# Tile tables in five pieces, tile loads ahead of shared stores, gate rows and last weights moved, in a two-layer adaLN kernel with a mixture of experts

## The chip, the cores and the metric

The kernel runs on one core of a Trainium2 chip. The time is that of one execution on the device in microseconds; the median of several runs counts. The trace comes from one execution under the hardware profiler; its times are microseconds from the start of the span.

## What is computed

Two layers over x of 8 x 256 tokens with 256 features, in float32. Each layer has an attention and a feed-forward part with adaptive layer norm (shift, scale and gate per batch). The change touches only the feed-forward part of the second layer, a mixture of 16 experts with a shared expert:

```python
scores = softmax(x @ gate_w.T)
topk_w, topk_ids = lax.top_k(scores, 6)
topk_w = topk_w / (topk_w.sum(-1, keepdims=True) + 1e-20)
combine = einsum('tk,tke->te', topk_w, one_hot(topk_ids, 16))
for e in range(16):                       # a scan in the reference
    out += combine[:, e, None] * swiglu(x, w13[e], w2[e])
out = out + swiglu(x, sw13, sw2)          # the shared expert
x = x + gb * out                          # gb: the gate row of the batch
```

There are 2048 tokens, each with 6 experts, inner width 176 (shared: 352).

## The kernel before

The work of each engine is written out by hand in one program per engine, with semaphores between them; an engine runs its program strictly in order. The two layers are staged over the 8 batches. While the last batches go through the first layer, their predecessors go through the second layer's attention and routing, and their normalized rows are kept in the DRAM tensor rows_kept and sent, six copies a token, to the places of their experts in the DRAM tensor expert_rows. The sends are indirect DMAs that POOL issues (send, from L676, twelve a batch); the last batch's twelve are the last.

Then comes one loop over steps q, the same in the programs of TensorE (from L2064), ScalarE (from L1029) and VectorE (from L1533). Steps 0 to 31 are the shared expert: 16 tiles of 128 tokens, two steps (two halves of the inner width) each. Steps 32 to 143 are 112 routed tiles of 128 rows of one expert each, one step each; the routed tile i has step 32 + i. The work of a tile is spread over several steps: at step q

- TensorE transposes the rows of the tile of step q + 2 (xT, L2038), multiplies gate and up for q + 1 (L1979), transposes hid of q (L2010) and multiplies down for q - 1 (L1979);
- ScalarE splits off the high part of x for q + 2 (L1009), takes the tanh for q + 1 (L978), the high part of hid for q (L986), and copies the result of q - 1 (tile_y, L1001) to shared_y (after every second shared step) or tile_y;
- VectorE makes the low part of x for q + 2 (hT_ffn_low, L1530), the weights and indices of a routed tile (L1524, L1525), the gate for q + 1 (L1341 to L1348), and the low part of hid for q (L1356, L1358).

Between these, lists name other work at a step, by batch and kind: SH_PE, SH_DVE and SH_ACT (from L477) hold the routing of the last two batches and, for VectorE at step 17, place and tables of the last batch. Tables (L1420) counts each expert's tiles and makes tile_table, from which SP takes the row and TensorE the expert of each routed tile; onehot (L1446) makes the table of tile against expert that weight (L1518) uses. Both run as one piece at step 17.

The expert weights are 32 halves, converted one half at a step. ScalarE makes the high part of a half (L1012), VectorE the low part (L1366). Halves 10 to 31 come at steps 6 to 27. The halves 0 to 9 are last: their raw data can be loaded only when what lies in their places is done with, the shared weights in places 0 to 3, and the token rows of the routing in places 4 to 9. At step 33 ScalarE waits for that and issues both loads (L1047 to L1055); at steps 36 to 45 (LAST_AT) it converts one of these halves each, behind a wait for both loads. TensorE waits for all halves at step 47.

SP issues the loads of the tiles and the stores of shared_y in one written order: the load of shared tile u, then the store of shared tile u - 3 (L586, L599). After the table is ready it issues the loads of routed tiles 0 to 3, with the stores of the last three shared tiles between them (L615 to L620), then eight loads of gate rows (gate_rows_all, L623, used only at the end of the kernel), then the other routed tiles' loads. A tile's load (L603 to L613) reads the table, waits for the place among four to be free, and is issued. POOL adds each routed tile's result into ffn_sums with an indirect DMA that accumulates (L760); the two sums take turns, and each scatter waits for the one two before it:

```python
po.wait_ge(added[i % 2], 16 * (i // 2))
po.indirect_dma_start(acc[i % 2][:, :], ..., YS[:, i % 4, :], None, compute_op=ALU.add)
```

At the end SP loads the sums, and VectorE adds them, multiplies by the gate rows and adds to x.

Of the kernel before, what the change touches and what calls it, by code (L numbers as in the profile page):

```python
# [21 lines left out]
ALU = mybir.AluOpType  # L22
# [3 lines left out]
P = 128  # L26
NB = 8
# [3 lines left out]
TT = T // P  # L31
# [6 lines left out]
TOPK = 6  # L38
# [3 lines left out]
SHH = 4  # L42
# [88 lines left out]
def spread(ap, axis, n):  # L131

    shape = list(ap.shape)
    shape[axis] = n
    return ap.to_broadcast(shape)
# [54 lines left out]
def adaln_two_layers(nc, x, consts, routeb, routef, padrows, cT, wmod, wq, wk, wv, wo, w13, w2, wk1, wv1, bcol1, wo1,  # L190
                     bo1, gate, moe, gate_rows, hs, xs, acc, out):
    ctx = ExitStack()
    with ctx:
# [260 lines left out]
        def before(jf):  # L454
# [26 lines left out]
                  4: [("max", B7), ("route2", B6)], 5: [("softmax", B7)], 6: [("place", B6)], 10: [("wo", B7), ("wo_add", B7), ("mean2", B7)],  # L481
                  11: [("norm2", B7)], 13: [("max2", B7)], 14: [("route", B7)], 15: [("route2", B7)], 17: [("place", B7), ("tables", B7)]}
        SH_ACT = {-1: [("modulate2", B6)], 0: [("modulate", B7)], 1: [("exp2", B6)], 2: [("kv", B7)], 3: [("row", B6)], 4: [("v", B7)],
# [8 lines left out]

        LAST_AT = list(range(4, 4 + LATE_AT))
        LAST_USED = 15
# [5 lines left out]
        def _(sp):  # L500
# [114 lines left out]
            for i in range(4):  # L615
                load_tile(i)
                if i < 3:
                    y = NTT - 3 + i
                    sp.wait_ge(s["y1_done"], y + 1)
                    sp.dma_start(acc[0][y * P:(y + 1) * P, :], YB[y % 2][:, :]).then_inc(sh_stored[y % 2], 16)  # L620
            sp.wait_ge(s["onehot"], 1)
            for b in range(NB):
                sp.dma_start(GBALL[:, b, :], spread(gate_rows[1, b:b + 1, 1, :], 0, P)).then_inc(gates_stored, 16)  # L623
            for i in range(4, NT):
                load_tile(i)
            for par in range(2):
                sp.wait_ge(added[par], 16 * (NT // 2))
# [137 lines left out]
        def _(act):  # L765
# [245 lines left out]
            def high_half(n):  # L1011
                nc.scalar.activation(WALL[:, n, 0, :], raw_half(n), ACT.Copy).then_inc(late_high, 1)  # L1012
# [16 lines left out]
            for q in range(-2, NSH + NT + 1):  # L1029
                if q + 2 < NSH and q % 2 == 0:  # L1030
                    x_high((q + 2) // 2)
                if NSH <= q + 2 < NSH + NT:
                    x_high(tile_of(q + 2))
                if 0 <= q + 1 < NSH + NT:
                    tile_tanh(q + 1)
                if 0 <= q < NSH + NT:
                    tile_high(q)
                if 0 <= q - 1 and (q - 1 >= NSH or q % 2 == 0):
                    tile_y(tile_of(q - 1))
                for what, b in SH_ACT.get(q, ()):  # L1040
                    chain(what, b)
                n = late_at(q)
                if n is not None:
                    lot = max(i for i, (lo, _) in enumerate(LOTS) if lo <= n)
                    act.wait_ge(ld_late[lot], 16)
                    high_half(n)
                if q == NSH + 1:  # L1047
                    act.wait_ge(s["low"], G0 + NSH)
                    act.wait_ge(s["down_used"], G0 + NSH)
                    for par in range(2):  # L1050
                        act.wait_ge(sent[par], 16 * TT * TOPK * (NB // 2))
                        act.wait_ge(kept[par], 16 * (NB // 2))
                    for n in (1, 0):
                        lo, hi = RAWS[n]
                        act.dma_start(RAW[n][:, :, 1, :], moe[:, lo:hi, :]).then_inc(ld_last, 16)  # L1055
                if q - NSH in LAST_AT:
                    act.wait_ge(ld_last, 32)
                    high_half(LATE_AT - 1 - LAST_AT.index(q - NSH))


        @block.vector
        def _(dve):
# [357 lines left out]
            def tables(st):  # L1420
# [6 lines left out]
                lt = RFL[:, F_LT - off:F_LT - off + EXP * EXP].rearrange("p (e f) -> p e f", e=EXP)  # L1427
                col = RFL[:, F_COL - off:F_COL - off + 1]
                tiles, ends, starts, done = (TE[:, i, :] for i in range(4))
# [4 lines left out]
                st(dve, dve.tensor_reduce(ends, CMP[:, :, :], AX.X, ALU.add))  # L1434
                st(dve, dve.tensor_tensor(starts, ends, tiles, ALU.subtract))
                st(dve, dve.tensor_scalar(done, ends, col, None, ALU.is_le))
                st(dve, dve.tensor_reduce(TS[:, 0:1], done, AX.X, ALU.add))
# [7 lines left out]

            def onehot(st):  # L1446


                at = spread(RFL[:, 0:NT].rearrange("p (i a) -> p i a", a=1), 2, EXP)
                ends, starts = (spread(TE[:, i:i + 1, :], 1, NT) for i in (1, 2))  # L1450
                st(dve, dve.tensor_tensor(OH[:, :, :], at, starts, ALU.is_ge))
                st(dve, dve.tensor_tensor(OHT, at, ends, ALU.is_ge))
                dve.tensor_tensor(OH[:, :, :], OH[:, :, :], OHT, ALU.subtract).then_inc(s["onehot"], 1)
                dve.wait_ge(s["onehot"], 1)

            def chain(what, b):
# [44 lines left out]
                if what == "tables":  # L1501
                    tables(order)
                    onehot(order)

# [643 lines left out]
```

## Time and profile before

| | |
|---|---|
| median of 3 runs | 1155.79 us (1142.73 to 1159.71) |
| profiled execution, its own time | 1149.41 us |
| its span | 1147.7 us |
| TensorE busy | 946.2 us (82%) |
| VectorE busy | 697.0 us (61%) |
| ScalarE busy | 456.6 us (40%) |
| GpSimd (POOL) busy | 454.5 us (40%) |
| DMA | 129.01 MB, mean 112 GB/s |

The profile names engines PE (TensorE), PEld (its weight load), DVE (VectorE), ACT (ScalarE), POOL (GpSimd) and SP (SyncE); SPq, ACTq and POOLq are the queues on which they issue DMAs. A busy share is an average over stages with different limits, so a stage is read from its own stretch of the timeline. In a timeline row stand the start, the length, the engine, the line of the kernel, the operation, what it writes from what it reads, the count, and in brackets how long the engine stood idle before and what ended that.

### The profile page before, as it was taken

Reading aid. Unit: us, or ns where it says so; the run is one execution under the profiler, and the core shown is the slowest. Engines: PE = TensorE matmul, PEld = TensorE weight load, DVE = VectorE, ACT = ScalarE, POOL = GpSimd, SP = SyncE. Lnnn points to the kernel's source line nnn. Section 1 sums busy time; section 2 is a strip of 40 time slices with the busy share of each in tenths; the row PEclk is TensorE's granted clock in tenths of the full one; section 3 lists DMA queues with packets and bytes.
Section 4 is the critical chain, followed back from the end, with each engine's and each line's share of the span. In section 5 each row is a group of like instructions: output and inputs, shape, how many; then the busy total and the mean of one; then the engine's idle time right before and its main releaser. Section 6 shows DMA issues by size and latency. Waiting matters only on the chain. (4 is left out here: it accounts for less than half of the span.)

```text
span 1147.7 us, 21153 instructions
## 1 busy us (share of the span) xinstructions
PE 946.2 (82%) x6577; PEld 747.5 (65%) x6577; DVE 697.0 (61%) x2192; ACT 456.6 (40%) x1120; POOL 454.5 (40%) x479
## 2 busy tenths in 40 slices
PE   5769739759899899889889988786959999999970
PEld 2326626636757667657657668685958989889860
DVE  3753805724856746756747745588738766666645
ACT  2323214234354343253353434353636555455530
POOL 0412114122243442461451444543126566666660
PEclk9758959969989968889789898797989999999995
DMA  9940952930000000010110101652265666666657
GB/s 364 366 159 28 321 202 70 315 129 1 7 25 32 33 31 26 33 42 15 49 35 13 45 31 58 232 210 82 84 210 107 116 118 125 114 117 125 119 80 227
DMA packets 68665, 129.01 MB, mean 112 GB/s; under 512 B 7984, under 2 KB 58928, under 8 KB 67136
## 3 DMA queue, kind: packets, MB, share of 16 engines
q1 hardware_dynamic: 40352, 48.60, 13.7%
q0 software_dynamic: 20736, 28.85, 13.1%
q10 hardware_dynamic: 7472, 50.22, 12.8%
q8 instruction: 59, 0.97, 0.3%
q14 instruction: 46, 0.38, 0.1%
HBM read 91.95 MB, written 75.42 MB: 146 GB/s over the span
## 5 line engine op out<-in xcount | busy, mean ns | idle before, releaser
L760 POOL DMA_INDIRECT ffn_sums<-tile_y,tile_index x112 | 174.9, 1562 | 137.4 <-ACT tile_y L1001 109.2
L1979 PE MATMUL psum<-moe_weights,hT_ffn_high 128*128 (+1 forms) x576 | 134.6, 357 | 18.1 <-DVE hT_ffn_low L1530 17.8
L1235 DVE TENSOR_REDUCE minus_max<-psum 128x2 f32<-128x512 f32 (+1 forms) x192 | 119.1, 682 | 34.6 <-PE psum L1831 27.1
L657 POOL TENSOR_TENSOR hid_low<-hid,hid_high 128x256 fp32r<-128x256 f32 x64 | 46.8, 732 | 221.2 <-ACT hid_high L812 221.2
L716 POOL TENSOR_SCALAR_AFFINE_SELECT probs<-probs 128x512 f32<-128x512 f32 x128 | 82.1, 655 | 96.2 <-ACT probs L942 72.1
L686 POOL DMA_INDIRECT expert_rows<-token_rows,places x96 | 99.3, 1034 | 50.7 <-DVE places L1418 26.4
L1979 PEld LDWEIGHTS psum<-moe_weights,hT_ffn_high 128*128 128x128 f32 x576 | 93.5, 195 | 25.5 <-issue 19.7
L942 ACT ACTIVATE probs<-psum 128x1024 f32<-128x1024 f32 x64 | 65.6, 1025 | 111.4 <-PE psum L1899 111.3
L1979 PE MATMUL psum<-moe_weights,hid_high 88*128 (+1 forms) x576 | 106.2, 308 | 0.3 <-DVE hid_low L1358 0.3
L1530 DVE TENSOR_TENSOR hT_ffn_low<-psum,hT_ffn_high 128x256 fp32r<-128x256 f32 x128 | 54.1, 422 | 81.2 <-ACT hT_ffn_high L1009 80.9
L1899 PE MATMUL psum<-q_stack,k_stack 26*128 26x512 f32 x128 | 56.3, 524 | 55.9 <-issue 37.2
L1309 DVE COPY ctx_raw<-psum 128x256 f32<-128x256 f32 x64 | 27.0, 422 | 111.4 <-PE psum L1886 111.2
L1001 ACT ACTIVATE tile_y<-psum 128x256 f32<-128x256 f32 x112 | 43.1, 385 | 94.8 <-DMA ffn_sums<-tile_y,tile_index 85.6
L1979 PEld LDWEIGHTS psum<-moe_weights,hid_high 88*128 88x128 f32 x576 | 79.9, 195 | 0.9 <-issue 0.7
L1979 PE MATMUL psum<-moe_weights,hT_ffn_low 128*128 (+1 forms) x288 | 71.5, 330 | 0.0
L1899 PEld LDWEIGHTS psum<-q_stack,k_stack 26*128 26x128 f32 x128 | 22.8, 221 | 72.8 <-issue 47.0
L2038 PE MATMUL psum<-ident,tile_rows 128*128 128x128 f32 x256 | 52.5, 287 | 18.2 <-DMA tile_rows<-expert_rows 9.5
L978 ACT ACTIVATE hid<-psum 128x176 f32<-128x176 f32 x144 | 45.8, 318 | 53.6 <-PE psum L1979 51.9
L1584 PE MATMUL psum<-hT_ffn_high,w_high 128*128 128x256 f32 x256 | 61.8, 326 | 5.0 <-ACT hT_ffn_high L799 2.7
L1826 PE MATMUL psum<-mask_bf,ident_bf 128*128 128x256 bf16 (+1 forms) x192 | 46.2, 324 | 17.7 <-DVE minus_max L1235 16.3
L986 ACT ACTIVATE hid_high<-psum 88x256 fp32r<-88x256 f32 x144 | 54.9, 382 | 12.5 <-PE psum L2010 11.9
L1979 PE MATMUL psum<-moe_weights,hid_low 88*128 (+1 forms) x288 | 58.8, 286 | 0.0
(264 smaller groups left out, 2281.0 us busy)
## 6 DMA issues: line engine op xcount, KB each, us to landing
expert_rows<-in_padrows ACTq DMA_DIRECT2D x8, 4608.0 KB, 32.7
tile_rows<-expert_rows SPq DMA_DIRECT2D x112, 144.0 KB, 2.3
acc_rows<-ffn_sums SPq DMA_DIRECT2D x16, 256.0 KB, 6.0
moe_raw<-in_moe ACTq DMA_DIRECT2D x3, 1216.0 KB, 11.7
moe_raw<-in_moe ACTq DMA_DIRECT2D x2, 1824.0 KB, 14.0
setup_area<-in_wmod SPq DMA_DIRECT2D x2, 1536.0 KB, 12.8
moe_raw<-in_moe ACTq DMA_DIRECT2D x1, 2432.0 KB, 26.3
ffn_sums<-in_padrows ACTq DMA_DIRECT2D x1, 2048.0 KB, 31.4
```

Source lines behind the costliest of these rows:

```text
L657: po.tensor_tensor(HL[i][:, :], HB[i][:, :], HH[i][:, :].bitcast(F32), ALU.subtract)\
L686: po.indirect_dma_start(xs[:, :], bass.IndirectOffsetOnAxis(ap=IDX[par][:, tt, k:k + 1], axis=0), HR[:, par, tt, :], None).then_inc(sent[p ...
L716: po.affine_select(out=pr, in_=pr, compare_op=ALU.is_ge, fill=0.0, base=0, pattern=[[0, REP], [1, P]], channel_multiplier=-1).then_inc(s[" ...
L760: po.indirect_dma_start(acc[i % 2][:, :], bass.IndirectOffsetOnAxis(ap=IX[:, i:i + 1], axis=0), YS[:, i % 4, :], None, compute_op=ALU.add) ...
L942: nc.scalar.activation(PR[g % 2][:, 0:4 * T], SPA, ACT.Exp, scale=SC0).then_inc(s["exp_done"], 1)
L986: nc.scalar.activation(HH[q % 3][0:HK, :], BK[h_bank(q)][0:HK, 0:T], ACT.Copy, scale=0.5 if q < NSH else 1.0).then_inc(s["high"], 1)
L1235: dve.tensor_reduce(to, B_MAX[gg].rearrange("p (r t) -> p r t", r=REP if u == 0 else 2), AX.X, ALU.max, negate=True).then_inc(s["max_done" ...
L1530: dve.tensor_tensor(HFL[:, u % 2, :], BK[a_bank(u)][:, 0:D], HFH[:, u % 2, :].bitcast(F32), ALU.subtract)\
L1584: ins = mm(out, w[wi], m[mi], start=first, stop=last)
L1899: ins = mm(SPA[:, i * 512:(i + 1) * 512], KST[R, c, 0:P], QST[R, c, 2 * i:2 * i + 2, :], start=True, stop=True)
L1979: ins = mm(out, x(k, xs_), w(k, ws), start=(first and n == 0), stop=(last and n == 5), skip_group_check=True)
L2038: ins = nc.tensor.transpose(BK[a_bank(u)][:, k * P:(k + 1) * P], XT[:, u % 4, k * P:(k + 1) * P], ident)
```

## The change

- Tables is cut in two (tables at step 17, tables2 at step 18), and onehot in three (from_start at step 19, past_end at 21, onehot at 23). The instructions are the same.
- SP issues the loads of routed tiles 0 to 3 one after another, and the stores of the last three shared tiles after them.
- The eight loads of gate rows are issued one each behind the loads of routed tiles 24, 32, ... 80.
- The raw data of halves 4 to 9 are loaded by ScalarE at step 22 (NSH - 10), behind a wait for all sends and kept rows; those of halves 0 to 3 at step 33 as before. Halves 9 to 4 are converted at steps 28 to 33, halves 3 to 0 at steps 39 to 42.

```diff
-                  11: ..., 17: [("place", B7), ("tables", B7)]}
+                  11: ..., 17: [("place", B7), ("tables", B7)], 18: [("tables2", B7)],
+                  19: [("from_start", B7)], 21: [("past_end", B7)], 23: [("onehot", B7)]}
...
-        LAST_AT = list(range(4, 4 + LATE_AT))
+        LAST_AT = [-4, -3, -2, -1, 0, 1, 7, 8, 9, 10]
...
             for i in range(4):
                 load_tile(i)
-                if i < 3:
-                    y = NTT - 3 + i
-                    sp.wait_ge(s["y1_done"], y + 1)
-                    sp.dma_start(acc[0][y * P:(y + 1) * P, :], YB[y % 2][:, :]).then_inc(sh_stored[y % 2], 16)
-            sp.wait_ge(s["onehot"], 1)
-            for b in range(NB):
-                sp.dma_start(GBALL[:, b, :], spread(gate_rows[1, b:b + 1, 1, :], 0, P)).then_inc(gates_stored, 16)
+            for y in range(NTT - 3, NTT):
+                sp.wait_ge(s["y1_done"], y + 1)
+                sp.dma_start(acc[0][y * P:(y + 1) * P, :], YB[y % 2][:, :]).then_inc(sh_stored[y % 2], 16)
             for i in range(4, NT):
                 load_tile(i)
+                if i % 8 == 0 and i // 8 - 3 in range(NB):
+                    b = i // 8 - 3
+                    if b == 0:
+                        sp.wait_ge(s["onehot"], 1)
+                    sp.dma_start(GBALL[:, b, :], spread(gate_rows[1, b:b + 1, 1, :], 0, P)).then_inc(gates_stored, 16)
...
+                if q == NSH - 10:
+                    for par in range(2):
+                        act.wait_ge(sent[par], 16 * TT * TOPK * (NB // 2))
+                        act.wait_ge(kept[par], 16 * (NB // 2))
+                    act.dma_start(RAW[1][:, :, 1, :], moe[:, SHH:LATE_AT, :]).then_inc(ld_last, 16)
                 if q == NSH + 1:
                     act.wait_ge(s["low"], G0 + NSH)
                     act.wait_ge(s["down_used"], G0 + NSH)
-                    for par in range(2):
-                        act.wait_ge(sent[par], 16 * TT * TOPK * (NB // 2))
-                        act.wait_ge(kept[par], 16 * (NB // 2))
-                    for n in (1, 0):
-                        lo, hi = RAWS[n]
-                        act.dma_start(RAW[n][:, :, 1, :], moe[:, lo:hi, :]).then_inc(ld_last, 16)
+                    act.dma_start(RAW[0][:, :, 1, :], moe[:, 0:SHH, :]).then_inc(ld_last, 16)
                 if q - NSH in LAST_AT:
-                    act.wait_ge(ld_last, 32)
-                    high_half(LATE_AT - 1 - LAST_AT.index(q - NSH))
+                    n = LATE_AT - 1 - LAST_AT.index(q - NSH)
+                    act.wait_ge(ld_last, 16 if n >= SHH else 32)
+                    high_half(n)
...
-            def onehot(st):
+            def onehot(st, n):
...
-                st(dve, dve.tensor_tensor(OH[:, :, :], at, starts, ALU.is_ge))
-                st(dve, dve.tensor_tensor(OHT, at, ends, ALU.is_ge))
-                dve.tensor_tensor(OH[:, :, :], OH[:, :, :], OHT, ALU.subtract).then_inc(s["onehot"], 1)
-                dve.wait_ge(s["onehot"], 1)
+                if n == 0:
+                    st(dve, dve.tensor_tensor(OH[:, :, :], at, starts, ALU.is_ge))
+                if n == 1:
+                    st(dve, dve.tensor_tensor(OHT, at, ends, ALU.is_ge))
+                if n == 2:
+                    dve.tensor_tensor(OH[:, :, :], OH[:, :, :], OHT, ALU.subtract).then_inc(s["onehot"], 1)
+                    dve.wait_ge(s["onehot"], 1)
```

## Rows read from the trace of the kernel before

**Rows 1.** The page's chain that ended last, by engine and line.

```profile
DMA ffn_sums<-tile_y,tile_index 16%; PE psum L1979 7%; ACT tile_y L1001 2%; DMA moe_raw<-in_moe 1%; PE psum L1584 1%; PE psum L2038 1%; PE psum L2010 1%; DMA tile_rows<-rows_kept 1%; DVE acc_rows L1557 0%; DVE residual L1558 0%; DVE acc_rows L1555 0%; DMA tile_rows<-expert_rows 0%; DVE moe_weights L1366 0%; DMA acc_rows<-ffn_sums 0%; PE psum L1571 0%
```

**Rows 2.** Timeline of POOL, the scatters i = 0, 5, 19 and 111.

```profile
845.00 1.62 POOL L760 DMA_INDIRECT ffn_sums<-tile_y,tile_index  x1 [36.70 <-ACT tile_y L1001]
...
865.83 2.12 POOL L760 DMA_INDIRECT ffn_sums<-tile_y,tile_index  x1 [2.99 <-ACT tile_y L1001]
...
902.17 1.55 POOL L760 DMA_INDIRECT ffn_sums<-tile_y,tile_index  x1 [1.49 <-ACT tile_y L1001]
...
1119.04 1.55 POOL L760 DMA_INDIRECT ffn_sums<-tile_y,tile_index  x1 [1.06 <-DMA ffn_sums<-tile_y,tile_index]
```

**Rows 3.** Timeline of PE, steps 19 (gate and up), 28, 30, 33, 38.

```profile
800.57 1.51 PE L1979 MATMUL psum<-moe_weights,hT_ffn_high 128*128 128x352 f32 x4 [9.26 <-DVE hT_ffn_low L1530]
...
821.72 0.38 PE L2038 MATMUL psum<-ident,tile_rows 128*128 128x128 f32 x2
...
826.04 0.44 PE L2038 MATMUL psum<-ident,tile_rows 128*128 128x128 f32 x2
...
839.66 0.69 PE L2038 MATMUL psum<-ident,tile_rows 128*128 128x128 f32 x2 [3.70 <-DMA tile_rows<-expert_rows]
...
860.95 1.43 PE L1979 MATMUL psum<-moe_weights,hT_ffn_high 128*128 x4 [4.34 <-DVE hT_ffn_low L1530]
```

**Rows 4.** Timeline of DVE, step 17 to the start of step 24.

```profile
790.25 0.42 DVE L1430 TENSOR_TENSOR tile_y<-psum,route_tables 128x256 f32<-128x256 f32 x1
...
794.06 2.02 DVE L1451 TENSOR_TENSOR tile_onehot<-route_tables,tile_ends 128x1792 bf16<-128x1792 f32 x1
...
798.17 1.09 DVE L1453 TENSOR_TENSOR tile_onehot<-tile_onehot,tile_y 128x1792 bf16<-128x1792 bf16 x1
799.29 0.80 DVE L1366 TENSOR_TENSOR moe_weights<-moe_raw,moe_weights 128x608 fp32r<-128x608 f32 x1
800.01 0.41 DVE L1530 TENSOR_TENSOR hT_ffn_low<-psum,hT_ffn_high 128x256 fp32r<-128x256 f32 x1
...
801.29 0.78 DVE L1366 TENSOR_TENSOR moe_weights<-moe_raw,moe_weights 128x608 fp32r<-128x608 f32 x1
...
815.02 0.41 DVE L1530 TENSOR_TENSOR hT_ffn_low<-psum,hT_ffn_high 128x256 fp32r<-128x256 f32 x1
```

**Rows 5.** Timeline of SP's queue, the last shared store and what follows.

```profile
836.42 0.32 SPq L620 DMA_DIRECT2D ffn_sums<-shared_y  x1
837.48 0.35 SPq L613 DMA_DIRECT2D tile_rows<-expert_rows  x1
837.88 3.76 SPq L623 DMA_DIRECT2D gate_rows_all<-gate_rows  x8
```

**Rows 6.** Timeline of ACT, steps 33 and 36.

```profile
843.86 0.38 ACT L1001 ACTIVATE tile_y<-psum 128x256 f32<-128x256 f32 x1 [0.90 <-PE psum L1979]
844.07 0.97 ACTq L1055 DMA_DIRECT2D moe_raw<-in_moe  x2
...
858.83 0.71 ACT L1012 ACTIVATE moe_weights<-moe_raw 128x608 fp32r<-128x608 f32 x1 [4.21 <-DMA moe_raw<-in_moe]
```

**Rows 7.** Windows: us, busy PE, PEld, DVE, ACT, POOL, PEclk, DMA share, GB/s.

```profile
804.00:805.00 1.00, 1.00 (x6) 1.00 (x6) 0.89 (x2) 0.27 (x2) 0.70 (x2) 0.50 0.31 120
```

**Rows 8.** DMA queue 0 in 809 to 809.5 and 809.5 to 810: packets, MB, share.

```profile
q0 software_dynamic: 28, 0.08, 50.0%
...
q0 software_dynamic: 6, 0.00, 0.5%
```

**Rows 9.** Timeline of POOL, one of the last batch's twelve sends.

```profile
794.41 2.49 POOL L686 DMA_INDIRECT expert_rows<-token_rows,places  x1 [0.30 <-issue]
```

**Rows 10.** DMA issues, count, KB, us to landing: page, 843.2 to 844.5, 846 to 848.

```profile
tile_rows<-expert_rows SPq DMA_DIRECT2D x112, 144.0 KB, 2.3
...
moe_raw<-in_moe ACTq DMA_DIRECT2D x1, 1824.0 KB, 9.8
...
tile_rows<-expert_rows SPq DMA_DIRECT2D x2, 144.0 KB, 7.6
```

More of the change, by code:

```diff
@@ L481, in adaln_two_layers @@
                   4: [("max", B7), ("route2", B6)], 5: [("softmax", B7)], 6: [("place", B6)], 10: [("wo", B7), ("wo_add", B7), ("mean2", B7)],
-                  11: [("norm2", B7)], 13: [("max2", B7)], 14: [("route", B7)], 15: [("route2", B7)], 17: [("place", B7), ("tables", B7)]}
+                  11: [("norm2", B7)], 13: [("max2", B7)], 14: [("route", B7)], 15: [("route2", B7)], 17: [("place", B7), ("tables", B7)], 18: [("tables2", B7)],
+                  19: [("from_start", B7)], 21: [("past_end", B7)], 23: [("onehot", B7)]}
         SH_ACT = {-1: [("modulate2", B6)], 0: [("modulate", B7)], 1: [("exp2", B6)], 2: [("kv", B7)], 3: [("row", B6)], 4: [("v", B7)],
@@ L1427, in tables @@
                 lt = RFL[:, F_LT - off:F_LT - off + EXP * EXP].rearrange("p (e f) -> p e f", e=EXP)
-                col = RFL[:, F_COL - off:F_COL - off + 1]
                 tiles, ends, starts, done = (TE[:, i, :] for i in range(4))
@@ L1435, in tables, with tables2 @@
                 st(dve, dve.tensor_tensor(starts, ends, tiles, ALU.subtract))
+            def tables2(st):
+                off = F_ROW
+                col = RFL[:, F_COL - off:F_COL - off + 1]
+                tiles, ends, starts, done = (TE[:, i, :] for i in range(4))
                 st(dve, dve.tensor_scalar(done, ends, col, None, ALU.is_le))
@@ L1502, in chain @@
                     tables(order)
-                    onehot(order)
+                if what == "tables2":
+                    tables2(order)
+                if what in ("from_start", "past_end", "onehot"):
+                    onehot(order, ("from_start", "past_end", "onehot").index(what))
             start0(0)
```

## The prediction

> **What bounds the kernel now.** I read the chain that ended last first. Its largest piece is the indirect DMA that adds a finished tile into ffn_sums, 16% of the span [rows 1]: the last third of the kernel is paced by these scatters, each waiting for the scatter two before it. So I read their times next [rows 2]. The first begins at 845.00, the sixth (i = 5) at 865.83, the twentieth (i = 19) at 902.17, the last (i = 111) at 1119.04. From i = 19 to the end that is 216.87 us for 92 tiles, 2.36 us each; from i = 5 to 19 it is 36.34 us for 14, 2.60 each; from i = 0 to 5 it is 20.83 us for 5, 4.17 each. Thus the end is the start of the scatters, plus 111 paces, plus whatever the first tiles lose over the pace. The change can pay in two ways: the scatters start earlier, or the first ones stand less.
>
> What stands before and between them I read in TensorE's timeline [rows 3]. It stood 9.26 us before 800.57, for VectorE; 3.70 before the fourth routed tile's transpose at 839.66, for that tile's load; 4.34 before 860.95, for VectorE, behind ScalarE. At the first, VectorE was building the tile tables from 790.25 to 799.29 [rows 4]. At the second, SP issued the load at 837.48 only after the last shared store (836.42), which waits for the last shared result [rows 5]. At the third, ScalarE waited 4.21 us for the last raw weights, asked for at 844.07 [rows 6]. After the first stall the granted clock was 0.50, the lower of the two levels, 1.2 GHz [rows 7].
>
> **The change part by part.** All sums go by the profiled execution (span 1147.7, its own time 1149.41); the median of the three runs is 6.4 us above that, and I put the gain on the median.
>
> *Tables in five pieces.* Nothing is removed: 9.04 us of VectorE work stay (790.25 to 799.29), and the same steps hold them. An even step of the loop costs VectorE 2.00 us (from one weight half at 799.29 to the next at 801.29), of which the half takes 0.72 and the low part of x 0.41; an odd step lacks the 0.41. The two remaining gate-and-low groups are thus about 0.9 [rows 4]. From 790.25 to the low part of x that opens step 24 VectorE has 9.04, seven halves (5.0), three even rests (3.9) and three odd rests (2.7): 20.6, so 810.9 if it never waits. Before, this instruction ran at 815.02 [rows 4]. The pieces therefore give at most 4.1 us, not 9.26: VectorE has little free time in these steps, and a piece costs nearly its own length. The tile numbers that SP and TensorE wait for now come with the second piece near 796, the one-hot table near 812.5; the first routed transpose is at 826.04 [rows 3], so nobody is late for them.
>
> *First half of the last weights at step 22.* This adds a wait: at the end of step 22 ScalarE waits until every routed row has been sent and kept. Behind it in ScalarE's order stand, in step 23, the tanh for step 24, the high part of hid and a weight half; VectorE's gate waits for the tanh, TensorE's transpose of hid for the gate. The rows' last bytes leave between 809 and 809.5, and only six empty packets follow in the next half microsecond [rows 8], so the wait ends near 809.6. By the count above ScalarE gets there between 806 and 809. Two DMA issues took 0.97 [rows 6], one takes 0.5; the tanh some 0.4, like the copy of 0.38 [rows 6]; VectorE then has the gate and low group 0.9, the last piece 1.12 (798.17 to 799.29) and a half 0.72 [rows 4]. So step 24 opens at 809.6 + 0.5 + 0.4 + 0.9 + 1.1 + 0.7 = 813.2: the gain of both edits together is 815.0 - 813.2 = 1.8 us. Bounds: 4.1 if the sends end earlier, -3.0 if they end 4.8 later.
>
> Why they could end later: one send that began beside the first long table instruction took 2.49 us [rows 9]. The Trainium skill (SBUF — State Buffer, SBUF: two separate sides) says that VectorE and GpSimd share a port pair that one of them holds for a whole instruction, also against a VectorE instruction with two SBUF inputs; the row agrees for the long one. By that rule the weight halves, which have two such inputs, would hold the sends too, as a rival below counts it. I take no such delay, since the same number of long table instructions meets the sends as before.
>
> The transfer (1824 KB) took 9.8 us when issued together with the other [rows 10]. From 810 it lands near 820; its first use is step 28 on ScalarE, near 822.5. Nothing waits. The load of the last shared tile, issued near 813.7 beside it, may take up to the 7.6 us that a tile load took beside such a transfer [rows 10], and would land at 821.3, when the transpose (821.72 before [rows 3], 819.9 now) needs it: cost 0 to 1.4, and I take 0.3, since half of that traffic was the other transfer. The Trainium skill (DMA: Bandwidth & Descriptors, Queues, rings and completion order) has the engines turn between queues packet by packet, by which this load would hardly be late; the 7.6 us speak against it.
>
> *Tile loads ahead of the stores; the other weights last.* Before, the first routed transpose was at 826.04 and the fourth at 839.66: 13.6 us for three steps. Two steps just before took 4.32 (821.72 to 826.04) [rows 3], so I count 2.3 a step, with the moved weight halves in them. Loads 0 to 3 now follow each other 1.06 us apart (836.42 to 837.48 with a store between [rows 5]) and are there. Steps 30 to 33 end at 826.04 + 9.2 = 835.24, and the first scatter follows 1.1 later, as 845.00 follows the copy at 843.86 [rows 2, 6]: 836.35 against 845.00, a gain of 8.65 on top of the 1.8.
>
> The next wait: load 4 still stands behind the last shared store, which needs step 32, done at 832.94. Copy 0.4, store, 1.06 to the load: 834.5; landing 2.3 later (the median of all 112 [rows 10]), 836.8; needed at 835.24. TensorE stands 1.6 us. So i = 1 scatters at 836.35 + 2.3 + 1.6 = 840.25, i = 2 at 842.55, i = 3 a pair of paces (4.7) after i = 1 at 844.95, i = 5 at 849.65. The second transfer (1216 KB), issued at step 33 beside the first two scatters and loads 5 to 7, may cost 0 to 2; I take 0.7, so i = 5 comes at 850.35 instead of 865.83: a gain of 15.5, the 8.65 in it, on top of the 1.8. ScalarE's 4.21 us wait is in this sum and gone: its data is needed at step 39, 13 us after the issue.
>
> *From i = 5 to 19* the scatters can hold the later pace: 14 times 2.36 is 33.0 instead of 36.34. Whether the 2.60 came from what is removed I can't tell; 0 to 3.3, I take 1.7.
>
> *Gate rows.* Eight loads of 128 KB leave the place between loads 3 and 4 (3.76 us of SP [rows 5], in the 15.5) and fall among the scatters, one in eight tiles. SP has time there. Each may hold a scatter under way by 0 to the 0.47 that SP needs for one; I take 0.2 each, 1.6.
>
> Sum: 1.8 - 0.3 + 15.5 + 1.7 - 1.6 = 17.1 us. 1155.8 - 17.1 = 1138.7.
>
> **The rivals.** *All goes well.* The sends end early (4.1 instead of 1.8), the pace is 2.36 from i = 5 (3.3 instead of 1.7), gate loads and transfers cost nothing (1.6 + 0.3 + 0.7): 17.1 + 2.3 + 1.6 + 2.6 = 23.6 us, 1132.2. For it: each term lies within its bounds. Against: all must hold.
>
> *ScalarE is held longer at step 22.* If each of the six weight halves of steps 17 to 22 held the sends for its 0.80 us [rows 4], they would end 4.8 later, and the 1.8 would become -3.0: a gain of 12.3, 1143.5. For it: the 2.49 row [rows 9]. Against: halves ran beside sends before, too.
>
> *The scatters were not waiting for what is removed.* If the first 19 need their 57.17 us (845.00 to 902.17) anyway, only the earlier start counts: 8.65 + 1.8 - 0.3 - 1.6 = 8.6, 1147.2. Against: the standing times of TensorE add up to what the first five lose.
>
> *The gate loads cost more than the rest brings, and the kernel becomes slower.* They now lie in the stretch where each scatter waits for an earlier one, and a delay of both chains is never won back. Beside large traffic a tile load took 7.6 instead of 2.3 [rows 10]; if each gate load held the scatters by such 5.3 us, 42.4 would be lost: 1155.8 - 18.7 + 42.4 = 1179.5. From 18.7 / 8 = 2.3 us each the gain is gone. Against: 128 KB is a twenty-fourth of that traffic.
>
> **How the numbers follow.** Chances: the forecast 0.55; all well 0.20; ScalarE held 0.12; early scatters unchanged 0.10; gate loads 0.03. More than 2% (which a measurement of this kernel can about tell from no change) is 23.1 us: all well reaches it, and the forecast's own spread a little: faster 0.25, slower 0.03, the rest 0.72. The range goes from a little under the best case (the runs of before lie between 1142.73 and 1159.71, so the median itself is uncertain downward) to the two lesser cases: 1127 to 1148.
>
> **What would show it.** Right: TensorE's one stall of 9 us is gone, with some of about 2 us in steps 19 to 24; ScalarE stands at step 22 until about 809.6; step 24 opens near 813; the first scatter is near 834.9, i = 5 near 848.9, i = 19 near 883; one stall of about 2 us before the fifth routed transpose; none for weights. Wrong: a longer wait of ScalarE at step 22 or 28, a scatter pace above 2.36 around the gate loads, or the stall of the tables gone without a trace.

## The result and the profile after

The change made the kernel faster, by less than half of what was forecast: 1146.37 us (median of 20 runs, 1138.93 to 1155.88) against 1154.46 (20 runs of before, 1142.73 to 1161.77) with a ratio of 0.9941 and the interval 0.9912 to 0.9969. The medians are 8.1 us apart; the ratio leaves out executions more than 1.5% above the fastest of their kernel (three of before) and gives 6.8 us of 1154.5, where the sum had 17.1. The profiled execution of after took 1145.07 us, its span 1143.3.

The chain that ended last, on the page of after, answers to [rows 1]:

```profile
DMA ffn_sums<-tile_y,tile_index 17%; PE psum L1993 6%; ACT tile_y L1003 2%; PE psum L1598 1%; DMA tile_rows<-rows_kept 1%; PE psum L2052 1%; PE psum L2024 1%; DVE moe_weights L1369 1%; DMA tile_rows<-expert_rows 1%; DVE acc_rows L1571 0%; DVE residual L1572 0%; DVE acc_rows L1569 0%; DMA acc_rows<-ffn_sums 0%; PE psum L1585 0%; PE psum L1657 0%
```

The load of the last weights (moe_raw) is no longer in this line; the scatters' own DMA has grown from 16% to 17%. The scatters i = 0, 1, 2, 5, 19 and 111 in POOL's timeline of after, for [rows 2]:

```profile
834.73 1.62 POOL L762 DMA_INDIRECT ffn_sums<-tile_y,tile_index  x1 [26.69 <-ACT tile_y L1003]
838.62 1.57 POOL L762 DMA_INDIRECT ffn_sums<-tile_y,tile_index  x1 [2.27 <-issue]
844.92 1.55 POOL L762 DMA_INDIRECT ffn_sums<-tile_y,tile_index  x1 [4.72 <-ACT tile_y L1003]
...
852.71 1.55 POOL L762 DMA_INDIRECT ffn_sums<-tile_y,tile_index  x1 [0.30 <-issue]
...
889.66 1.55 POOL L762 DMA_INDIRECT ffn_sums<-tile_y,tile_index  x1 [1.18 <-ACT tile_y L1003]
...
1114.27 1.55 POOL L762 DMA_INDIRECT ffn_sums<-tile_y,tile_index  x1 [1.01 <-DMA ffn_sums<-tile_y,tile_index]
```

Against [rows 2] the first scatter is 10.3 us earlier, i = 5 is 13.1, i = 19 is 12.5, the last only 4.8. What the start won is given back, most of it behind i = 19. TensorE's timeline of after, for [rows 3]: step 19, step 24, and the fifth and sixth routed transposes.

```profile
800.49 1.51 PE L1993 MATMUL psum<-moe_weights,hT_ffn_high 128*128 128x352 f32 x4 [2.00 <-DVE hT_ffn_low L1544]
...
814.32 0.88 PE L1993 MATMUL psum<-moe_weights,hT_ffn_high 128*128 128x352 f32 x4 [1.06 <-DVE hT_ffn_low L1544]
...
835.08 0.44 PE L2052 MATMUL psum<-ident,tile_rows 128*128 128x128 f32 x2 [1.52 <-DMA tile_rows<-expert_rows]
...
839.86 0.54 PE L2052 MATMUL psum<-ident,tile_rows 128*128 128x128 f32 x2 [2.41 <-DMA tile_rows<-expert_rows]
```

The 9.26 us are gone, with stalls of 1 to 2 us in their place. The stall at the fifth transpose is there as forecast (1.52); the 2.41 at the sixth was not in the sum, and the granted clock fell to 0.52 behind it. This is the view of windows of after (columns as in [rows 7]):

```profile
840.00:842.00 2.00, 2.00 (x9) 1.90 (x9) 0.58 (x4) 0.38 (x1) 0.20 (x1) 0.52 1.11 254
```

Why tile 5 was late stands in SP's queue, in ScalarE's queue and in the chain of waits (start, length, what), all of after:

```profile
832.94 1.50 SPq L614 DMA_DIRECT2D tile_rows<-expert_rows  x2
```

```profile
833.65 0.37 ACTq L1057 DMA_DIRECT2D moe_raw<-in_moe  x1
```

```profile
834.09 5.73 DMA tile_rows<-expert_rows
```

The first of these rows holds loads 4 and 5, the second the weight transfer of step 33. Load 5 was on its way from 834.09, 0.4 us behind that transfer. It took 5.73 us, where the median of all tile loads was 2.3 [rows 10].

Step 24 opened and ScalarE's new wait ended where these rows of after (VectorE, then ScalarE) stand:

```profile
813.76 0.42 DVE L1544 TENSOR_TENSOR hT_ffn_low<-psum,hT_ffn_high 128x256 fp32r<-128x256 f32 x1
```

```profile
810.15 0.38 ACTq L1053 DMA_DIRECT2D moe_raw<-in_moe  x1
810.62 0.32 ACT L980 ACTIVATE hid<-psum 128x176 f32<-128x176 f32 x1 [2.39 <-PE psum L1993]
```

### The profile page after: what moved, and what is told of

Same layout as the page of the kernel before. It is cut to its first block and busy times, and to the rows that moved or that the text cites. A ratio compares the mean times of both kernels' runs of the same rounds, so it can differ in the third digit from the quotient of the medians.

```text
span 1143.3 us, 21156 instructions
## 1 busy us (share of the span) xinstructions
PE 946.3 (83%) x6577; PEld 745.1 (65%) x6577; DVE 695.8 (61%) x2192; ACT 454.9 (40%) x1120; POOL 454.3 (40%) x479
## 5 line engine op out<-in xcount | busy, mean ns | idle before, releaser
L1993 PEld LDWEIGHTS psum<-moe_weights,hT_ffn_high 128*128 128x128 f32 x576 | 93.1, 194 | 24.3 <-issue 18.5
L988 ACT ACTIVATE hid_high<-psum 88x256 fp32r<-88x256 f32 x144 | 55.0, 382 | 13.7 <-PE psum L2024 13.3
L2024 PE MATMUL psum<-ident,hid 128*88 128x128 f32 x288 | 55.9, 276 | 3.1 <-DVE hid_low L1359 2.8
## 6 DMA issues: line engine op xcount, KB each, us to landing
setup_area<-in_wmod SPq DMA_DIRECT2D x2, 1536.0 KB, 12.5
```

Of the source, the lines that this page charges most:

```text
L988: nc.scalar.activation(HH[q % 3][0:HK, :], BK[h_bank(q)][0:HK, 0:T], ACT.Copy, scale=0.5 if q < NSH else 1.0).then_inc(s["high"], 1)
L1993: ins = mm(out, x(k, xs_), w(k, ws), start=(first and n == 0), stop=(last and n == 5), skip_group_check=True)
L2024: ins = nc.tensor.transpose(BK[h_bank(q)][0:HK, k * P:(k + 1) * P], HB[q % 3][:, k * HK:(k + 1) * HK], ident)
```

## The experiments

The time at which the last batch's place table is written (places, a VectorE instruction just before the tables) varied between 783.3 and 798.4 us over these profiles, for reasons upstream of the change. So I read every profile from that instruction on. The table gives, in us: where step 24 opens, where scatters i = 0 and i = 111 begin, and how long the stretches between scatters took. The last column belongs to the eight places i = 14, 22, ... 70, beside which SP issues the gate loads (it runs some ten tiles ahead of the scatters). At each place I take the longer of two stretches, from scatter i to i + 2 and from i + 1 to i + 3, and the column is the sum of the eight.

```
kernel                 step 24  i=0   0-5   5-19  5-111  i=111  pairs
before                   24.9   54.8  20.8  36.3  253.2  328.9   40.3
r1_before                23.7   53.3  18.6  36.8  259.0  330.9   41.6
after                    24.1   45.1  18.0  36.9  261.6  324.6   46.6
r2_after                 24.1   45.3  16.9  37.0  258.2  320.5   45.7
e1_gates_early           24.4   49.2  18.2  35.9  255.1  322.5   40.0
e2_gates_x4              24.1   45.1  17.6  39.4  301.1  363.8   76.6
e3_weights_35            24.3   47.6  16.2  35.4  258.6  322.5   46.5
e4_before_gates          24.8   53.6  20.6  37.3  261.8  335.9   45.8
e5_wait_24               22.1   43.3  15.7  36.4  261.3  320.3   47.2
e6_one_piece             24.8   46.9  15.4  36.9  263.2  325.4   46.3
e7_loads_6               23.8   46.4  13.7  36.5  257.7  317.8   41.4
e8_loads_6_wait_24       21.2   43.4  13.9  36.2  256.9  314.3   40.7
e9_loads_6_only          24.1   45.3  13.8  36.9  264.0  323.1   49.7
e10_small_transfer       23.9   46.4  13.1  36.5  261.2  320.7   47.6
```

**The gate loads.** First run: after, with the eight loads behind the loads of tiles 0 to 3 and out of the scatters.

```diff
+            sp.wait_ge(s["onehot"], 1)
+            for b in range(NB):
+                sp.dma_start(GBALL[:, b, :], spread(gate_rows[1, b:b + 1, 1, :], 0, P)).then_inc(gates_stored, 16)
             for y in range(NTT - 3, NTT):
...
-                if i % 8 == 0 and i // 8 - 3 in range(NB):
```

> The changed kernel with one edit: the eight loads of gate rows stand behind the loads of routed tiles 0 to 3 and ahead of the last three shared stores, where SP waits anyway. Theory (each gate load among the scatters holds a pair of scatters by about 1 us, some 8 us in all): the pairs that were slow every eighth tile (i = 14, 22, 30, ... 62) are no slower than the others, the pace from i = 19 to 83 falls from 2.44 to about 2.36 us, and the time falls by about 7 us against the changed kernel: a ratio to the kernel before of about 0.988. Rival (the scatters' pace is what it is, and the slow pairs come from elsewhere): pace and time stay, ratio 0.994.

It took 1140.54 us, ratio to before 0.9894 (0.9838 to 0.9951); after has 0.9941, so the edit brings 0.0047, 5.4 us, though the two intervals overlap. The stretch i = 5 to 111 shrank from 261.6 (258.2 in the second profile) to 255.1, and the pairs from 46 to 40, as the theory expected. The first scatter came 4 us later (49.2 against 45.2), for two reasons. In ScalarE's timeline of e1 the copy of a shared result waited 2.29 us for a shared store, since the eight loads now stand ahead of the last stores.

```profile
829.59 0.38 ACT L1001 ACTIVATE shared_y<-psum 128x256 f32<-128x256 f32 x1 [2.29 <-DMA ffn_sums<-shared_y]
```

The other is TensorE's clock. These are windows of e1, of e3 below and of after, each of 4 us from about 24 us after places:

```profile
807.50:811.50 4.00, 3.73 (x15) 3.35 (x15) 3.02 (x9) 1.91 (x5) 0.00 (x0) 0.50 1.01 366
```

```profile
815.00:819.00 4.00, 3.63 (x15) 3.25 (x15) 2.94 (x8) 1.81 (x5) 0.00 (x0) 0.50 1.04 379
```

```profile
814.00:818.00 4.00, 3.68 (x27) 3.66 (x28) 3.83 (x10) 2.15 (x7) 0.00 (x0) 1.00 0.91 327
```

In e1 and e3 the granted clock is 0.50, the lower level, behind stalls of TensorE of 1.92 and 2.70 us at step 23; in after it is 1.00, behind one of 1.59. The only edit of e3 comes later, and its first scatter is 2.4 us late all the same, so this part isn't owed to the gate loads.

Second run: the opposite, three further copies of each gate row into a tensor of DRAM that nothing reads, behind each gate load.

```diff
+                    for c in range(3):
+                        sp.dma_start(spare[c, b], spread(gate_rows[1, b:b + 1, 1, :], 0, P)).then_inc(gates_stored, 16)
```

> The changed kernel with three further copies of each gate row, of the same size, into a spare DRAM tensor that nothing reads, behind each of the eight gate loads. Theory (gate loads hold the scatters, about 1 us each): the slow pairs stay at the same tiles and grow by 2 to 4 us each, the time grows by 15 to 30 us, ratio 1.007 to 1.02. Rival (they are harmless): the same pairs, ratio 0.994.

1185.86 us, ratio 1.0298 (1.024 to 1.0355), more than the 15 to 30 us expected: 24 copies cost 41 us (the last scatter, 322.55 in the mean of the two profiles of after, to 363.8), 1.7 each. A scatter shows it. These are scatters i = 30 to 33 of e1, of after and of e2 in POOL's timeline; in the latter two a gate load is issued between them.

```profile
912.65 1.55 POOL L760 DMA_INDIRECT ffn_sums<-tile_y,tile_index  x1 [1.03 <-ACT tile_y L1001]
914.64 1.55 POOL L760 DMA_INDIRECT ffn_sums<-tile_y,tile_index  x1 [0.44 <-ACT tile_y L1001]
917.18 1.55 POOL L760 DMA_INDIRECT ffn_sums<-tile_y,tile_index  x1 [0.99 <-ACT tile_y L1001]
919.22 1.55 POOL L760 DMA_INDIRECT ffn_sums<-tile_y,tile_index  x1 [0.49 <-ACT tile_y L1001]
```

```profile
916.47 1.55 POOL L762 DMA_INDIRECT ffn_sums<-tile_y,tile_index  x1 [1.22 <-ACT tile_y L1003]
918.32 1.55 POOL L762 DMA_INDIRECT ffn_sums<-tile_y,tile_index  x1 [0.30 <-ACT tile_y L1003]
921.95 1.55 POOL L762 DMA_INDIRECT ffn_sums<-tile_y,tile_index  x1 [2.08 <-ACT tile_y L1003]
923.81 1.55 POOL L762 DMA_INDIRECT ffn_sums<-tile_y,tile_index  x1 [0.30 <-ACT tile_y L1003]
```

```profile
925.41 1.55 POOL L764 DMA_INDIRECT ffn_sums<-tile_y,tile_index  x1 [0.40 <-ACT tile_y L1005]
927.92 1.55 POOL L764 DMA_INDIRECT ffn_sums<-tile_y,tile_index  x1 [0.96 <-ACT tile_y L1005]
931.32 1.55 POOL L764 DMA_INDIRECT ffn_sums<-tile_y,tile_index  x1 [1.86 <-ACT tile_y L1005]
938.74 1.55 POOL L764 DMA_INDIRECT ffn_sums<-tile_y,tile_index  x1 [5.87 <-ACT tile_y L1005]
```

From i = 30 to 32 it is 4.53 us in e1, 5.48 in after and 5.91 in e2, and from 31 to 33 it is 4.58, 5.49 and 10.82. SP's queue has the loads at the place, in after and in e2:

```profile
917.28 0.34 SPq L614 DMA_DIRECT2D tile_rows<-expert_rows  x1
917.67 0.43 SPq L627 DMA_DIRECT2D gate_rows_all<-gate_rows  x1
919.10 0.34 SPq L614 DMA_DIRECT2D tile_rows<-expert_rows  x1
```

```profile
926.61 0.43 SPq L627 DMA_DIRECT2D gate_rows_all<-gate_rows  x1
927.09 1.79 SPq L629 DMA_DIRECT2D spare_rows<-gate_rows  x3
```

The reading "<-ACT tile_y" isn't the cause: ScalarE runs ahead and had made the copies for these scatters 5 to 12 us before. But it shows the cause, since its copy of tile i + 4 waits for the DMA of scatter i, as scatter i + 2 does. These are ScalarE's copies of tile 34 in e1, of tile 34 in after and of tile 35 in e2:

```profile
916.50 0.39 ACT L1001 ACTIVATE tile_y<-psum 128x256 f32<-128x256 f32 x1 [1.25 <-DMA ffn_sums<-tile_y,tile_index]
```

```profile
921.28 0.38 ACT L1003 ACTIVATE tile_y<-psum 128x256 f32<-128x256 f32 x1 [2.11 <-DMA ffn_sums<-tile_y,tile_index]
```

```profile
938.06 0.38 ACT L1005 ACTIVATE tile_y<-psum 128x256 f32<-128x256 f32 x1 [6.29 <-DMA ffn_sums<-tile_y,tile_index]
```

So the DMA of scatter 30 was done some 3.9 us after POOL began it in e1 (912.65 to 916.50) and 4.8 in after (916.47 to 921.28), and that of scatter 31 in e2 after 10.1 (927.92 to 938.06): it is the scatter's own DMA that takes longer beside the loads. The other way in which a gate load could hold the scatters, by making the tile load behind it late, is not seen in after: from 890 to 1000 us TensorE waits for no tile load.

Third run: before, with nothing changed but the gate loads, which go where after has them.

```diff
-            sp.wait_ge(s["onehot"], 1)
-            for b in range(NB):
-                sp.dma_start(GBALL[:, b, :], ...).then_inc(gates_stored, 16)
             for i in range(4, NT):
                 load_tile(i)
+                if i % 8 == 0 and i // 8 - 3 in range(NB):
...
```

> The kernel before with only the gate loads moved to the places behind tiles 24 to 80. Theory: SP issues the load of tile 4 about 3.7 us earlier, which wins at most the 1.5 us for which TensorE stood there, since the weights hold step 36 anyway; the scatters lose about 8 us after i = 14: ratio 1.004 to 1.007. Rival (harmless among the scatters): ratio 0.998 to 1.0.

Slower than before, as the theory expected: 1157.11 us, ratio 1.0049 (1.0019 to 1.0079), 5.7 us. With this the cost of the gate loads is shown from both sides. Over all profiles, i = 5 to 111 took 261.2 us in the mean of the eight with the loads among the scatters (258.2 to 264.0; e2 left out) and 256.4 in that of the five without (253.2 to 259.0). The pairs took 46.9 (45.7 to 49.7) against 40.8 (40.0 to 41.6). That is 4.9 to 6.1 us for eight loads, 0.6 to 0.8 each.

**The second weight transfer.** After, with that transfer two steps later:

```diff
-                if q == NSH + 1:
+                if q == NSH + 3:
```

> The changed kernel with one edit: the second weight transfer is issued at step 35 instead of 33. Theory (issued at step 33 it runs beside the loads of tiles 4 and 5, and tile 5's landing of 5.7 us makes TensorE stand 2.4 us and drops its clock): TensorE does not stand before the sixth routed transpose, scatter i = 2 begins 6.3 us or less after i = 0 instead of 10.2, and some of the 4 us come back, 1 to 4 us, ratio 0.991 to 0.993. Rival (the transfer costs the same wherever it lies, since the scatters then are beside it): scatter i = 5 is where it was, near 852.7, ratio 0.994.

1144.77 us, ratio 0.996 (0.9922 to 0.9997): no difference to after can be seen. The stall at the sixth routed transpose is gone; the one at the fifth is left in TensorE's timeline:

```profile
839.03 0.44 PE L2052 MATMUL psum<-ident,tile_rows 128*128 128x128 f32 x2 [1.56 <-DMA tile_rows<-expert_rows]
```

But POOL's timeline of e3 now has the delay at the scatter i = 3, by the DMA of an earlier scatter:

```profile
844.69 1.55 POOL L762 DMA_INDIRECT ffn_sums<-tile_y,tile_index  x1 [0.53 <-issue]
850.05 1.55 POOL L762 DMA_INDIRECT ffn_sums<-tile_y,tile_index  x1 [3.81 <-DMA ffn_sums<-tile_y,tile_index]
```

So in these two profiles the transfer delays the small DMA that lies beside it, tile load or scatter, and moving it two steps moves the delay: scatter i = 5 begins 63.8 us after places, where after has 63.1 and 62.2. The rival came true. Of these 63.8 us some 2.4 are the late start by the lower clock, so a gain of that size could hide in them. Next, after with the transfer cut to 38 of its 608 columns, and the conversion of these four halves, at steps 39 to 42, with it; the rest of the halves is left out of the product:

```diff
-                    act.dma_start(RAW[0][:, :, 1, :], moe[:, 0:SHH, :]).then_inc(ld_last, 16)
+                    act.dma_start(RAW[0][:, :, 1, 0:38], moe[:, 0:SHH, 0:38]).then_inc(ld_last, 16)
```

> The changed kernel with the second weight transfer cut from 608 to 38 columns (1216 to 76 KB), and only these columns converted; the rest of the four halves keeps other weights, so this part of the experts' product is left out. Theory (the transfer beside loads 4 to 7 and the first scatters costs about 4 us): TensorE stands before the fifth routed transpose (1.5 us, the store) and hardly before the sixth, the sixth scatter begins 58 to 60 us after the places (63.1 in the changed kernel). Rival (the transfer is harmless, the store alone makes the loads late): 62 to 63.

One execution: 1141.23 us. The scatters 0 to 5 took 13.1 us, against 18.0 and 16.9 in the two profiles of after (mean 17.45): by this one profile the transfer costs 4.4 us there. TensorE's timeline of e10 has the stall at the fifth transpose and none at the sixth:

```profile
836.05 0.44 PE L2054 MATMUL psum<-ident,tile_rows 128*128 128x128 f32 x2 [1.54 <-DMA tile_rows<-expert_rows]
```

Then after, with loads 4 and 5 ahead of the last shared store, so that they are issued before that transfer:

```diff
             for y in range(NTT - 3, NTT):
+                if y == NTT - 1:
+                    load_tile(4)
+                    load_tile(5)
...
-            for i in range(4, NT):
+            for i in range(6, NT):
```

> The changed kernel with the loads of tiles 4 and 5 ahead of the last shared store, the gate loads left among the scatters. Theory (loads 4 and 5 late behind the store and beside the second transfer cost some 4 us at the start, the gate loads some 6 later): the sixth scatter begins about 60 us after the last batch's places (63.1), the rest from there takes 259 to 263 us as in every kernel with gate loads among the scatters, ratio 0.989 to 0.992. Rival (the start does not carry to the end): ratio 0.994.

The scatters 0 to 5 took 13.8 us and TensorE waits for no tile's load, so the 4 us can be had with the transfer where it is. The time doesn't show it: 1144.36 us, ratio 0.994 (0.9902 to 0.9977), as after has and as the rival said. In the one profile i = 5 to 111 was the longest of the eight, 264.0 instead of 261.2; this execution took 1150.54 us, 6 more than the median, so it isn't a typical one. Whether the gain is really lost, and where, stays open. The same edit on top of e1:

> The kernel with the early gate loads, and the loads of tiles 4 and 5 ahead of the last shared store too. Theory (what the forecast missed at the start is the loads of tiles 4 and 5, late behind the store and beside the second weight transfer): TensorE does not stand before routed transposes 4 and 5, the sixth scatter begins 57 to 60 us after the last batch's places are computed instead of 63.1 in the changed kernel and 67.4 with the early gate loads alone, and the gain stays to the end: ratio to the kernel before 0.980 to 0.986. Rival (the scatters beside the transfer are late anyway, and set the pace): the sixth scatter at 63 or later, ratio 0.988 or more.

1149.57 us beside runs of before whose median was 1161.42, ratio 0.9884 (0.9831 to 0.9938), not to be told from e1 (0.9894). The theory had 0.980 to 0.986, so by the ratio the rival came true, though TensorE waits for neither load and the sixth scatter comes 60.1 us after places, at the edge of the 57 to 60 expected. By the profiles its last scatter is 4.7 us earlier than that of e1.

**The wait at step 22 and the pieces.** After with ScalarE's wait and the first transfer at step 24, and after with all five pieces at step 17 (one execution each, in a set of runs in which the median of before was 1161.42, so their times don't stand beside 1146.37):

```diff
-                if q == NSH - 10:
+                if q == NSH - 8:
```

> The changed kernel with only ScalarE's wait and the first transfer moved from step 22 to 24. Theory: ScalarE does not stand at step 22, the low part of x that opens step 24 runs 22 to 22.5 us after the places are computed (24.1 in the changed kernel, 24.85 before), the first scatter about 43.5 after them (45.1). Rival: 24 and 45.

```diff
-                  ... 17: [("place", B7), ("tables", B7)], 18: [("tables2", B7)], 19: [("from_start", B7)], 21: [("past_end", B7)], 23: [("onehot", B7)]}
+                  ... 17: [("place", B7), ("tables", B7), ("tables2", B7), ("from_start", B7), ("past_end", B7), ("onehot", B7)]}
```

> The changed kernel with all the tables again in one piece at step 17. Theory (the pieces and the wait at step 22 together win 1 to 2 us): TensorE stands 9 us before step 19's gate and up, ScalarE does not stand at step 22, step 24 opens 24.8 to 25.5 us after the places (24.1), the first scatter about 46 to 47 after them (45.1). Rival (the pieces win most of the 9 us): first scatter 50 or more after the places.

In e5 step 24 opens 2.0 us earlier than in after, and the first scatter comes 1.9 earlier (43.3 against the mean 45.2; 1146.55 us). In e6 the two are 0.7 and 1.7 later (1147.23 us). So the wait costs about 2 us, and the pieces bring about as much (1.7 here); together they are near nothing at step 24 (24.1 against 24.3, the mean of before). Both came as the theories had it.

The two profiles also split the 4.4 us of the second transfer. TensorE stood at the sixth routed transpose as long as in after, 2.15 and 2.22 us where after has 2.41 and 2.15, but its clock didn't fall behind the stall. This is e5, TensorE's timeline and a window:

```profile
843.75 0.44 PE L2052 MATMUL psum<-ident,tile_rows 128*128 128x128 f32 x2 [2.15 <-DMA tile_rows<-expert_rows]
```

```profile
844.00:846.00 2.00, 2.00 (x16) 1.88 (x15) 0.97 (x6) 0.98 (x3) 0.34 (x1) 1.00 1.13 266
```

With the clock at 1.00 the scatters 0 to 5 took 15.7 (e5) and 15.4 us (e6) instead of the 17.45 of after. So I estimate some 2.4 of the 4.4 us as the stall itself, and some 1.9 as the lower clock that followed it in both profiles of after.

**Both kernels again.** One more profile of each, unchanged:

> The kernel before once more, for a second profile. Theory (the gate loads among the scatters are what the later stretch lost): from the sixth scatter to the last it takes 252 to 257 us, as in the three kernels with early gate loads (255 to 258). Rival (the first profile was a fast one by chance): 259 or more.

> The changed kernel once more, for a second profile. Theory: from the sixth scatter to the last 259 to 263 us, with slow pairs of scatters at the tiles 14, 22, 30 and so on; first scatter about 45, sixth about 63 us after the places. Rival: the slow pairs move, or the stretch takes 255.

1154.29 and 1144.55 us. The second profile of before has 18.6 us from i = 0 to 5 and 259.0 from 5 to 111, where the one that the prediction read has 20.8 and 253.2. For r1 the rival came true, if barely (259 or more; the theory had 252 to 257): the first profile of before came from one of its shorter executions, 1149.41 us where the median is 1154.46. So a stretch of one kernel differs by 2 to 6 us between two executions, and the 8.4 us that after seemed to lose behind i = 5 (261.6 against 253.2) are in part the luck of one profile.

**A version that beats both.** Gate loads early, loads 4 and 5 ahead of the last store, the wait at step 24 (e7 and e5 together):

> As e7, and ScalarE's wait for the sends and the first weight transfer at step 24 instead of 22. Theory (the wait at step 22 holds ScalarE some 2 us, the pieces of the tables alone would win about 4): step 24 opens about 22.3 us after the places instead of 24.1, the sixth scatter comes 1 to 2 us earlier than in e7, ratio 0.001 to 0.002 lower than e7. Rival (VectorE bounds these steps either way): step 24 opens at 24, ratio as e7; or the transfer lands too late for step 28, and ScalarE stands there.

1141.98 us, ratio 0.9764 (0.9695 to 0.9832). Its interval lies below that of after (0.9912 to 0.9969). The medians of all runs, 1141.98 beside 1161.42 of before, give 0.983, and more than that should not be counted on. By the profile its last scatter is 15.6 us earlier than the mean of the two profiles of before, 1.4% of the time; what goes beyond that wasn't looked into. Step 24 opens at 21.2, earlier than expected. The difference to e7 in the ratios, 0.012, is more than the 3.5 us by which its last scatter is earlier; of these, 3.0 stand at the first scatter already. Part of them is the clock of e7, which had fallen behind the start of step 24 (granted 0.57 from 822.5 to 826.5, where e8 has 1.00 at the same distance from places).

## Why the prediction was wrong

I set the sum against the means of two profiles of each kernel, from the table above:

| stretch | forecast gain | measured gain |
|---|---|---|
| to the scatter i = 0 | 10.15 | 54.05 - 45.2 = 8.85 |
| i = 0 to 5 | 6.85 | 19.7 - 17.45 = 2.25 |
| i = 5 to 19 | 1.7 | 36.55 - 36.95 = -0.4 |
| i = 19 to 111 | -1.6 | 219.55 - 222.9 = -3.35 |
| sum | 17.1 | 7.35 |

The mechanism was right: the scatters pace the end, they start earlier, and what is won or lost by i = 5 is found again at the last scatter, to within the 3 us or so by which the stretch from there varies. Four terms were mis-sized.

*From 0 to 5, short by 4.6: the step that failed first.* The prediction gave the second transfer "0 to 2; I take 0.7". It costs 4.4 (17.45 against the 13.1 of e10), of which e5 and e6 put some 2.4 on TensorE's stall at the sixth routed transpose and some 1.9 on the lower clock behind it; for a fall of the clock the sum had no term. The stretch without it was right: 20.83 - 6.85 - 0.7 makes 13.3. The bound was drawn too low although a row for it stood in the text: a tile load took 7.6 us beside such transfers [rows 10]. I charged that to the last shared tile beside the first transfer, where it cost nothing to speak of, and not to tile 5 beside the second one. The Trainium skill (DMA: Bandwidth & Descriptors, Queues, rings and completion order) has the engines turn between queues packet by packet. I read from it that a small load beside a large transfer is hardly late, and the 5.73 us here disagree with that reading. The other 1.1 of this term is the profile of before, in which this stretch was longer than in its second (20.8 and 18.6, mean 19.7).

*Gate rows, in the last stretch: 1.6 forecast.* "I take 0.2 each" should have been 0.6 to 0.8, 4.9 to 6.1 us in all: e1, e2 and e4 show it by the ratios, the pairs by the trace. The bound "0 to the 0.47 that SP needs for one" was the wrong price. SP's time is not what holds a scatter; the load's traffic beside the scatter's DMA is. The table above has only 3.35, since the two profiles of after (mean 222.9 from i = 19 to 111) lie under the 224.6 of all eight with such loads, and one of the eight loads falls before i = 19. The rival in which gate loads make the kernel slower named the right mechanism, and in e4, where they stand alone, it came true; its price of 5.3 us each was some seven times too high, and the 2.3 from which it decides wasn't reached.

*From 5 to 19.* The 1.7 rested on the guess that the slower pace came from what is removed. It didn't: this stretch took 35.4 to 37.3 us in every kernel but e2. What makes it 2.6 a tile instead of 2.36 wasn't tried. The rival "the scatters were not waiting for what is removed" was right for this stretch, and wrong for the stretch from 0 to 5, which got down to 13.1 us.

*The start, short by 1.3.* The first scatter at 834.73 (forecast 834.9) and step 24 at 813.76 (forecast 813.2) look nearly exact, but this execution was 0.5 us earlier at places. From there on step 24 opened at 24.1 where 23.0 was forecast. ScalarE's wait is the reason: it ended 20.5 us after places (810.15), not 19.4 (809.6). The wait is the bound here, as forecast, and e5 shows it; with the wait two steps later step 24 opens at 22.1 (21.2 in e8), 2.2 (3.1) before the mean of before, so the 4.1 of the best case were not reached.

The rival "ScalarE is held longer at step 22" asked for six weight halves of 0.80 us that hold the sends, an end 4.8 later. POOL's timeline of after has two long sends, each beside a long table instruction, of which this shows one, and a send beside a weight half; VectorE's row of that half stands below:

```profile
795.15 0.96 POOL L688 DMA_INDIRECT expert_rows<-token_rows,places  x1 [0.30 <-issue]
...
797.68 2.33 POOL L688 DMA_INDIRECT expert_rows<-token_rows,places  x1 [0.30 <-issue]
```

```profile
795.51 0.78 DVE L1369 TENSOR_TENSOR moe_weights<-moe_raw,moe_weights 128x608 fp32r<-128x608 f32 x1
```

The other sends took 0.96 to 1.23 us, weight halves beside them or not. The long ones agree with the Trainium skill (SBUF — State Buffer, SBUF: two separate sides) that VectorE and GpSimd exclude each other for a whole instruction, with two SBUF inputs on VectorE only against a GpSimd instruction that reads SBUF; for the weight halves, which have two SBUF inputs too, these rows don't show it.

The measured 1146.37 lies inside the range, near its upper end (1148). That end came from the rivals and not from the forecast's own terms.

## What to carry to other kernels

A DMA that has "time" on its queue isn't free where a chain of small DMAs sets the end: price it by what it does to that chain (here 0.6 to 0.8 us for each 128 KB load), and put it where that chain has not begun. Before a bulk transfer is moved, list the small loads issued within its flight, and issue those that will be needed in it first. Where one profile gives the pace of a long stretch, take a second one before a gain of a few microseconds is read from their difference.

## What the runs showed of the hardware

- A tile load of 144 KB, issued 0.4 us behind a transfer of 1216 KB on another queue, landed after 5.73 us instead of 2.3.
- Loads of 128 KB that spread one DRAM row over 128 partitions lengthened the chained scatters by 0.6 to 0.8 us each; copies of such rows from DRAM to DRAM by 1.7 each (41 us for 24).
- Stalls of TensorE of 2.41 and 2.15 us were followed by the lower clock level in both profiles of after (granted 0.52 in the first, 1.2 GHz); matmuls that took 0.90 us before took 1.5 behind, so such a wait cost more than itself. In e5 and e6 stalls of 2.15 and 2.22 us at the same place were followed by a granted clock of 1.00, so here the length of the stall alone didn't decide it.
